# Moving key products and a shared expert chunk between stages of a two-layer transformer kernel

**Trace summary.** The page is one execution under the profiler, slowest core; times in us unless marked ns, Lnnn a source line. Parts: engine busy times, 40 slices in busy tenths (PEclk is TensorE's granted clock), DMA queues, the critical chain, the costliest instruction groups (busy, mean ns, idle before and its releaser), DMA issues.

```text
span 1180.8 us, 20741 instructions
## 1 busy us (share of the span) xinstructions
PE 1078.4 (91%) x7208; PEld 649.7 (55%) x7208; DVE 787.1 (67%) x1500; ACT 586.2 (50%) x1212; POOL 493.7 (42%) x868
## 2 busy tenths in 40 slices
PE   5899999999998598999978999898998999999997
PEld 3566675555554245777533454576775434545455
DVE  4899977888886331333576696687997465554655
ACT  2666637777778411333277546457784332121210
POOL 6999844666665255233225174473331000000001
PEclk8999999999999799999999999999999999999999
DMA  6965365555562122354513000121000000000000
GB/s 228 302 204 175 113 184 150 150 146 153 156 152 73 36 72 95 113 170 137 157 36 128 6 1 1 37 59 41 11 4 27 1 0 1 9 9 10 9 9 27
DMA packets 82315, 100.10 MB, mean 85 GB/s; under 512 B 13699, under 2 KB 69149, under 8 KB 81533
## 3 DMA queue, kind: packets, MB, share of 16 engines
q1 hardware_dynamic: 75491, 87.02, 25.6%
q0 software_dynamic: 3408, 9.34, 2.2%
q10 hardware_dynamic: 3314, 2.41, 0.6%
HBM read 59.57 MB, written 33.36 MB: 79 GB/s over the span
## 4 chain that ended last, share of the span: by engine, by line
PE 46%; DVE 7%; ACT 6%; DMA 3%; issue 3%; POOL 1%; POOLq 0%; ACTq 0%; DVEq 0%; SPq 0%
PE cps_h L3067 7%; PE cps_h L1675 4%; PE cps_h L2212 4%; DMA xrows<-c_xr,c_place_int 3%; PE cps_o L1694 3%; PE cps_h L3086 3%; DVE d_acc L2083 2%; PE cps_x L3100 2%; PE cps_t L2277 2%; PE cps_h L2698 2%; PE cps_x L3125 1%; PE cps_o L3125 1%; PE cps_t L3086 1%; PE cps_o L3086 1%; ACT e_kbd L2513 1%
## 5 line engine op out<-in xcount | busy, mean ns | idle before, releaser
L2829 POOL TENSOR_SCALAR f_rstd<-f_mv 128x1 f32<-128x1 f32 x16 | 3.8, 240 | 254.6 <-DVE f_mv L2981 254.5
L925 DVE TENSOR_REDUCE b_nm<-a_s 128x4 f32<-128x1024 f32 x64 | 78.1, 1221 | 33.6 <-PE a_s L1032 32.3
L2926 DVE TENSOR_TENSOR f_prod<-f_sg,f_kept 128x512 f32<-128x512 f32 (+1 forms) x48 | 33.2, 692 | 96.5 <-ACT f_kept L2857 92.6
L982 ACT ACTIVATE a_late<-a_qkv 128x512 f32<-128x512 f32 x128 | 76.3, 596 | 40.0 <-PE a_qkv L1080 39.4
L3067 PE MATMUL cps_h<-residT,w_f_w 128*128 128x512 f32 x176 | 82.5, 609 | 3.4 <-DVE f_inner L2963 1.9
L925 DVE TENSOR_REDUCE b_nm<-a_pt 128x4 f32<-128x1024 f32 x64 | 77.0, 1203 | 2.0 <-PE a_pt L1032 2.0
L982 ACT ACTIVATE a_late<-a_y 128x512 f32<-128x512 f32 x128 | 76.3, 596 | 1.9
L2851 ACT ACTIVATE f_sg<-cps_h 128x512 f32<-128x512 f32 (+1 forms) x24 | 14.3, 596 | 125.3 <-PE cps_h L3086 109.3
L1095 PE MATMUL a_o<-a_late,b_vt 128*32 128x256 f32 x1024 | 68.4, 385 | 5.8 <-ACT a_late L982 5.8
L1413 POOL DMA_INDIRECT routed<-c_out,c_target x39 | 37.5, 961 | 69.9 <-ACT c_out L1494 69.6
L2083 DVE SCALAR_TENSOR_TENSOR d_acc<-d_pad,d_cw,d_acc 128x512 f32<-128x512 f32 x72 | 58.4, 815 | 5.0 <-ACT d_acc L1984 3.3
(11 more groups left out here) (445 smaller groups left out, 2898.0 us busy)
## 6 DMA issues: line engine op xcount, KB each, us to landing
kparts<-a_rest SPq DMA_DIRECT2D x48, 192.0 KB, 3.9
a_rest<-a_rest SPq DMA_DIRECT2D x64, 128.0 KB, 3.0
xrows<-in_c_fill SPq DMA_DIRECT2D x13, 387.0 KB, 4.5
c_xrow<-xrows SPq DMA_DIRECT2D x39, 129.0 KB
c_back<-routed SPq DMA_DIRECT2D x16, 256.0 KB, 3.5
a_front<-kparts SPq DMA_DIRECT2D x12, 288.0 KB
a_front<-qparts SPq DMA_DIRECT2D x36, 96.0 KB
qparts<-b_xp SPq DMA_DIRECT2D x48, 64.0 KB, 2.7
```

The lines of the kernel that those rows point to most:

```text
L925: dve.tensor_reduce(nm[s % 2][:, 4 * n:4 * n + 4].rearrange("p (g h) -> p g h", h=2), s1[step % 2][:], AX.X, ALU.max, negate=True).then_in ...
L982: act.activation(pr[g % 8][:], s2[g % 2][:], ACT.Exp, scale=SCALE).then_inc(s2_out, 1)
L2926: dve.tensor_tensor(prod[n % 2][at], sg[n % 2][at], up, ALU.mult).then_inc(prod_done, 1)
```

**Starting point.**

| what | value |
|---|---|
| median of three runs | 1182.16 us |
| the profiled execution's own time | 1182.7 us |
| its span in the profile | 1180.8 us |
| TensorE busy | 1078.4 us (91%) |
| VectorE busy | 787.1 us (67%) |
| ScalarE busy | 586.2 us (50%) |
| GpSimd busy | 493.7 us (42%) |
| mean granted TensorE clock | 0.982 of full speed |
| scatter DMAs on the chain of waits | 10.1% of the stretch 330 to 720 us |

**Computes.**

```python
x = _layernorm(x + L0_attn(x))
x = _layernorm(x + L0_xattn(x, ctx_2048, ctx_2048, gamma))   # q, k, v are read as (B, D, L)
x = _layernorm(x + L0_ffn(x, Wr, Wg, Wu, Wd, Wsg, Wsu, Wsd))
x = _layernorm(x + L1_attn(x))
x = _layernorm(x + L1_xattn(x, ctx_2048, mask, ...))          # k = ctx_2048 @ wk.T
x = _layernorm(x + L1_ffn(x))

# L0_ffn: a shared expert for each token, and two of eight routed experts
shared = (silu(x @ Wsg.T) * (x @ Wsu.T)) @ Wsd.T              # 352 hidden
scores = softmax(x @ Wr.T); top 2 -> w_full
routed = sum over chosen e of w_full[e] * ((silu(x @ Wg[e].T) * (x @ Wu[e].T)) @ Wd[e].T)   # 176 hidden
```

**Patch.** Keys 0 to 4 are made at the end of the first cross attention: two behind step 142, three behind step 144, in banks and memory that are free there. ScalarE copies each out of PSUM and issues its store, and at its program's end waits for all these stores. The key weights are loaded over the values' weights. The shared expert's chunk 3 moves in front of the slots. Keys 5, 6 and 7 stand behind the slots. The keys between the shared expert's up and down are gone.

```diff
+    KEYS_STEP = {STEPS * (TILES + 2) - 2: (0, 1), STEPS * (TILES + 2): (2, 3, 4)}
...
         for s in range(TILES + 5):
+            if s == 3:
+                sp.wait_ge(rows_full, TILES)
+                sp.dma_start(wk[:], io["e_wk"]).then_inc(const, 16)
...
+    def keys_taken(act, j):
+        n = TILES + j
+        act.wait_ge(rows_full, n + 1)
+        act.activation(keys[j], key_bank[j % 4], ACT.Copy).then_inc(rows_out, 1)
+        act.wait_ge(rows_out, n + 1)
+        act.dma_start(k.keysT[:, j % 2, j // 2 * CHUNK:(j // 2 + 1) * CHUNK], keys[j]).then_inc(rows_kept, 16)
...
+            for j in KEYS_STEP.get(step, ()):
+                keys_taken(act, j)
+        act.wait_ge(rows_kept, 16 * (TILES + KEYS_EARLY))
...
+    def keys_turned(pe, j):
+        c, h = divmod(j, 2)
+        if j == 0:
+            pe.wait_ge(const, 48)
+            pe.wait_ge(s1_out, STEPS * TILES)
+        if j >= 4:
+            pe.wait_ge(rows_out, TILES + j - 3)
+        for kd in range(KD):
+            ins = pe.matmul(key_bank[j % 4], wk[:, kd, h * P:(h + 1) * P], k.ctxT[:, kd, c * CHUNK:(c + 1) * CHUNK],
+                            start=(kd == 0), stop=(kd == KD - 1))
         ins.then_inc(rows_full, 1)
...
             if n == TURN_AT and live(s - 4):
                 turn(s - 4)
+            for j in KEYS_STEP.get(step, ()):
+                keys_turned(pe, j)
...
+KEYS_EARLY, KEYS = 5, 2 * NCHUNK
...
# ScalarE, expert layer
-            for c in range(EARLY):
+            for c in range(NCHUNK):
                 for m in range(MS):
                     shared_silu(c, m)
-                    if c == 0 and m == 1:
-                        keys_taken(0)
-                        keys_taken(1)
-                keys_taken(2 + c)
-            keys_taken(5)
...
-            for c in range(EARLY, NCHUNK):
-                for m in range(MS):
-                    shared_silu(c, m)
             between(act, -1)
-            keys_taken(6)
-            keys_taken(7)
+            for j in range(KEYS_EARLY, KEYS):
+                keys_taken(j)
...
# VectorE, behind the slots
-            shared_product(EARLY, 0)
-            shared_product(EARLY, 1)
-            combine(0)
-            shared_product(EARLY, 2)
-            for h in range(1, 2 * EARLY - 2):
-                combine(h)
-            shared_sum(EARLY)
-            for h in range(2 * EARLY - 2, 2 * NCHUNK):
+            for h in range(2 * NCHUNK):
                 combine(h)
...
# TensorE, expert layer
             shared_up(0, 1)
-            pe.wait_ge(wk_in, 16)
-            make_keys(0)
-            make_keys(1)
             shared_up(0, 2)
-            for c in range(EARLY):
+            for c in range(NCHUNK):
                 if c >= 1:
                     for m in range(MS):
                         shared_up(c, m)
-                else:
-                    pe.wait_ge(placed, 2)
-                make_keys(2 + c)
                 shared_down(c)
-            make_keys(5)
...
-            for c in range(EARLY, NCHUNK):
-                for m in range(MS):
-                    shared_up(c, m)
-                shared_down(c)
-            make_keys(6)
-            make_keys(7)
+            for j in range(KEYS_EARLY, KEYS):
+                make_keys(j)
```

More of the change, by code:

```diff
@@ L715, in cross_attention @@
     ROWS_BETWEEN = 9
+    k.keysT = nc.dram_tensor("keysT", (P, 2, NTOK), F32, kind="Internal").ap()
     gamma, wv = sb("gamma", [P, 1]), sb("wv", [P, KD, D])
@@ L734, in cross_attention @@
         + [free.middle[:, G * D + n * D:G * D + (n + 1) * D] for n in range(2)] + [free.rest[:, at:at + D] for at in free.staging]
+    key_bank = [bank for half in (s_bank[:], pt_bank[:].rearrange("p (a b) c -> p a (b c)", a=2)) for bank in (half[:, 0, :], half[:, 1, :])]
+    wk, keys = wv, [free.middle[:, j * CHUNK:(j + 1) * CHUNK] for j in range(KEYS_EARLY)]
     rows_full, rows_out, rows_kept = sem("b_rows_full"), sem("b_rows_out"), sem("b_rows_kept")
@@ L1050, in values_natural @@
             ins = pe.matmul(values_ps[t], k.ctxT[:, kd, t * P:(t + 1) * P], wv[:, kd, :], start=(kd == 0), stop=(kd == KD - 1))
+        ins.then_inc(rows_full, 1)
+    def keys_turned(pe, j):
[8 more added lines that the diff above has]
+                            start=(kd == 0), stop=(kd == KD - 1))
         ins.then_inc(rows_full, 1)
@@ L1302, in layer0_experts @@
     E, F = NE, EF
-    MS, EARLY = 3, 3
+    MS = 3
     rows = [P, P, SHARED - 2 * P]
-    k.keysT = nc.dram_tensor("keysT", (P, 2, NTOK), F32, kind="Internal").ap()
     routed = nc.dram_tensor("routed", (2 * NTOK + XSLOTS * P, D), F32, kind="Internal").ap()
@@ L1332, in layer0_experts @@
         out, second, target = many(4, "out", [P, D]), many(2, "second", [P, 1]), [sb(f"target{v}", [P, 1], mybir.dt.uint32) for v in range(8)]
-        KEYS = 2 * NCHUNK
         ltT, wk, keys = sb("ltT", [P, CHUNK]), sb("wk", [P, KD, D]), many(KEYS, "keys", [P, CHUNK])
+        late_keys = {j: keys[0 if j == KEYS_EARLY else j] for j in range(KEYS_EARLY, KEYS)}
         acc, back = sb("acc", [P, TILES, D]), [many(2, f"back{n}", [P, TPC, D]) for n in range(2)]
@@ L1348, in layer0_experts @@
         shared_ps = o_ps[:].rearrange("p a (b n) -> p (a b) n", n=D)
-        key_bank = [x_ps[n] for n in (0, 0, 1, 0, 1, 0)] + t_ps
+        key_bank = [t_ps[j % 2] for j in range(KEYS)]
         wk_in, keys_full, keys_out, keys_kept = sem("c_wk_in"), sem("c_keys_full"), sem("c_keys_out"), sem("c_keys_kept")
@@ L1374, in keep_keys @@
             def keep_keys(j):
-                sp.wait_ge(keys_out, j + 1)
-                sp.dma_start(k.keysT[:, j % 2, j // 2 * CHUNK:(j // 2 + 1) * CHUNK], keys[j][:]).then_inc(keys_kept, 16)
+                sp.wait_ge(keys_out, j - KEYS_EARLY + 1)
+                sp.dma_start(k.keysT[:, j % 2, j // 2 * CHUNK:(j // 2 + 1) * CHUNK], late_keys[j][:]).then_inc(keys_kept, 16)
             sp.dma_start(wk[:], io["e_wk"]).then_inc(wk_in, 16)
@@ L1386, in sync @@
                 between(sp, s)
-                if s in range(24, 36, 2):
-                    keep_keys((s - 24) // 2)
             for v in range(4):
@@ L1400, in sync @@
                                  ).then_inc(back_in[h % 2], 16)
-            keep_keys(6)
-            keep_keys(7)
-            sp.wait_ge(keys_kept, 16 * KEYS)
+            for j in range(KEYS_EARLY, KEYS):
+                keep_keys(j)
+            sp.wait_ge(keys_kept, 16 * (KEYS - KEYS_EARLY))
         def gpsimd(gp, between):
@@ L1458, in keys_taken @@
             def keys_taken(j):
-                act.wait_ge(keys_full, j + 1)
-                act.activation(keys[j][:], key_bank[j][:], ACT.Copy).then_inc(keys_out, 1)
+                act.wait_ge(keys_full, j - KEYS_EARLY + 1)
+                act.activation(late_keys[j][:], key_bank[j][:], ACT.Copy).then_inc(keys_out, 1)
             act.wait_ge(lt_full, 1)
@@ L1600, in vector @@
                         shared_sum(c - 1)
-            shared_sum(EARLY - 1)
+            shared_sum(NCHUNK - 1)
             for i in range(XSLOTS + 3):
@@ L1637, in shared_up @@
                     pe.wait_ge(sprod, j - 1)
-                if c == EARLY and m < 2:
-                    pe.wait_ge(hT_out, XSLOTS)
                 for weight, bank in ((wsg, h_ps), (wsu, t_ps)):
@@ L1649, in shared_down @@
                     pe.wait_ge(acc_out, c)
-                if c == EARLY:
-                    pe.wait_ge(out_done, XSLOTS)
                 for t in range(TPC):
@@ L1661, in turn_x @@
                     pe.wait_ge(xT_out, s - 1)
-                else:
-                    pe.wait_ge(keys_out, 6)
                 for kd in range(KD):
@@ L1672, in up @@
                 else:
-                    pe.wait_ge(sprod, MS * EARLY)
+                    pe.wait_ge(sprod, MS * NCHUNK)
                 for kd in range(KD):
@@ L1691, in down @@
                 else:
-                    pe.wait_ge(acc_out, EARLY)
+                    pe.wait_ge(acc_out, NCHUNK)
                 for c in range(2):
@@ L1707, in make_keys @@
                 c, n = divmod(j, 2)
-                if 1 <= j < 6:
-                    pe.wait_ge(keys_out, j)
+                if j == KEYS_EARLY:
+                    pe.wait_ge(wk_in, 16)
+                    pe.wait_ge(hT_out, XSLOTS)
+                if j >= KEYS_EARLY + 2:
+                    pe.wait_ge(keys_out, j - KEYS_EARLY - 1)
                 for kd in range(KD):
@@ L1765, in tensor @@
                 between(pe, c)
-            pe.wait_ge(keys_out, KEYS)
+            pe.wait_ge(keys_out, KEYS - KEYS_EARLY)
     k.second = Programs(sync, gpsimd, scalar, vector, tensor), Left(h_ps, o_ps, t_all, t_ps, x_ps, sdown, rT_out, keys_kept, list(k.sems))
@@ L1930, in gpsimd @@
             gp.drain()
-            gp.wait_ge(left.keys_kept, 16 * 2 * NCHUNK)
+            gp.wait_ge(left.keys_kept, 16 * (KEYS - KEYS_EARLY))
             gp.wait_ge(dt_done, 1)
```

**Forecast.** The prediction took TensorE to bound both places. The norm's apply behind the slots coming 1.0 us later, plus 0.4 us of low clock, made 1.4 us: 1183.6 us, between 1180.4 and 1187.0.

**Effect.** Change in run time: +0.66%.

The changed kernel takes 1191.86 us (median of six runs, 1188.81 to 1193.65), against 1182.76 us for the kernel before in the same comparison. The ratio is 1.0066, with a 95% interval of 1.0038 to 1.0094: slower by about 7.8 us. The profiled execution took 1193.65 us, its span is 1191.8 us.

What follows compares the result with a forecast made beforehand.

Steps and rivals of the forecast that it cites:

- the five keys fit in the idle end of the cross attention: End of the cross attention: TensorE idles 9.55 us, five keys of 1.72 us take 8.6 us, and nothing starts earlier.
- the scatters hide TensorE's work before, and TensorE comes last after: Expert layer ahead of the slots: TensorE waits 3.26 us for rows before the change; afterwards TensorE is in front.
- the first slot would be 10.7 us later: Ahead of the slots: counted forward from 419.0, the first slot starts near 479.7, 10.7 us later.
- the slots would fill 3.4 us sooner: Start of the slots: without TensorE's idle the pipeline fills about 3.4 us sooner, so slots end 7.3 us later.
- the end of the slots would be partly hidden: Behind the slots: they end 7.3 us later, but the norm's apply moves only from 591.83 to 592.8, 1.0 us later.
- low clock behind the slots adds 0.4 us: Behind the slots: transposes at a low clock after a long idle add 0.4 us.
- The strongest way to the other side: Router's product: keys keep the clock up and halve its 3.61 us, giving back 2 us and more: 1180.5 us; no separate chance.

**Why the prediction was wrong.**

The forecast was 1183.6 us, 1.4 us slower, within 1180.4 and 1187.0. Measured was 1191.86, 7.8 us slower by the ratio. The direction was right; the size was off by more than a factor of five.

**The main cause of the slowdown** is the place of the shared expert's chunk 3. In front of the routed slots it makes TensorE, in place of the scatters, the last to be ready: the first slot's turn moves from 67.6 to 82.2 us after the router's first product. With the chunk alone put back behind the slots it is at 68.0 us, the last in-projection of the next stage moves from 338.6 to 330.4 (before: 329.5), and the kernel takes 1.0023 times the time before (0.9986 to 1.0061) instead of 1.0066. With the chunk not computed at all the last in-projection is at 324.9 and the ratio is 0.9925: in front the chunk costs 13.7 us by that mark and 16.7 by the ratios, of a length of 17.0; behind the slots 5.5 and 11.6. On one chip, 30 executions of three kernels with the chunk in front took 4.8 us more on average than 10 with it behind (95% interval 1.7 to 7.8). Behind the slots it hid in part under the last scatters, the loads back and the combining. The forecast had this cause, but too small.

**That the five keys fit in the idle end of the cross attention** held. From the first values' product to the router it takes 257.9 us, against 258.0.

**That the scatters hide TensorE's work before, and TensorE comes last after**, held. Before, TensorE waited 3.26 us for the first slot's rows; after, the trace shows no DMA wait there.

**That the first slot would be 10.7 us later** is the first step that failed: it was 14.6. The forecast counted forward from the shared expert's third pair of products and kept its start and its speed. But keys 0 and 1 had stood in the gap ahead of it. Without them TensorE idled 4.55 us, and the pair ran partly at 1.2 GHz (3.65 us for a product of 1.96), which cost 1.7 us: with filler in that gap the product kept its 1.96 us, and from it to the first slot it took 61.9 us instead of 63.6. The pair also began 1.1 us later after the router, as the turn of the router's output and the product behind it ran at the low clock (1.11 us against 0.66, and 3.47 against 1.88). This part can't be put down to the change: of six executions whose program is the same up to there, three had 1.11 us and three 0.65 or 0.66. The remaining 1.1 us is rounding: with its wait a chunk takes 17.17 us from down to down (the trace has the downs at 422.61 and 439.78 us), not 16.9, four times. The forecast's own terms also disagree: it named six keys or 10.3 us as taken out, with which the first slot would come at 476.5 us, but its 479.7 lets only the four keys' 6.9 us go that stood behind the third pair. The other two only left a gap of their own length. The page "TensorE: Matmul & The Clock Gate" of the Trainium skill, under "HAM oscillation — how this bites in real kernels", describes bursts that start at the lower clock after a long idle; the gap agrees: after 4.53 to 4.55 us of idle the product took 3.25 to 3.73 us in all four traces that have it, while each down behind a wait of 1.40 us in front of the slots kept its 5.46 us.

So taking the keys out of the front gave nothing. With the chunk in front and the keys left where they had been, the first slot was at 81.3 us after the router and the kernel at ratio 1.0048 (1.0012 to 1.0083), no slower than the whole change. Six products of 1.72 us had filled waits; three waits of 1.40, the gap, the slow pair and the late start of the pair took their place.

**That the slots would fill 3.4 us sooner** without the idle held: from the first turn to the third up it takes 4.2 us instead of 7.7.

**That the end of the slots would be partly hidden** held in mechanism and nearly in size. The apply came 15.3 us after the slots' end, 15.0 were forecast. Of the 11.2 us by which the slots ended late 5.4 were absorbed (5.9 forecast), so the miss in front came through almost in full.

**That low clock behind the slots adds 0.4 us** is the second step that failed. For the turns it was right (from the first apply to the first in-projection 4.2 us instead of 3.7), but it ended there. After 10.7 us of idle the first three in-projections of the next stage took 3.57, 3.60 and 3.30 us; in the kernel before only the first was slow (3.26, then 1.98). They alternate with turns and copies, so each delay counts: 3.3 us by the time-step product. What this is worth could not be had back: with 8.75 us of filler in the idle the three took 1.98 us each, but the clock fell right behind them, and the last in-projection was only 0.5 us earlier. Nor does the idle decide alone: in the four traces with over 10 us of idle there 11 of the 12 in-projections were slow (3.1 to 3.8 us), in the four without it (the kernel before, the chunk behind with and without filler in front, the filler behind) 3 of 12.

The terms: 1.4 us forecast, 3.9 more in front, 0.5 less absorbed, 3.3 of low clock: 9.1 us, which is the last in-projection's delay.

**The strongest way to the other side**, that the keys at the end of the cross attention keep the clock up until the router's product, did not happen in the profiled execution: the product took 3.65 us against 3.61. In the other five traces with these keys it took 3.20 to 3.64, so at most 0.4 of the 2 us.

What stays open: in the profiled execution 6.2 us more were lost between the last in-projection and the final stage, at a granted clock of 0.50 to 0.66. That loss also shows in executions with the chunk behind (4.8 us), with the chunk left out (4.5), with filler behind the slots (4.4) and with all keys as before (3.0); with filler in the gap it was 0.0 with the chunk in front and 1.5 with it behind. So it does not go with the chunk's place; why it comes, and whether the change makes it more frequent, was not measured. Also open is the rest of the slowdown with the chunk behind: 1.0023 cannot be told from 1.

**What to carry to other kernels.**

Filler work between dependent products is not free to remove: count what it covers, the waits and the clock, before its length is booked as a gain. Work moved ahead of a stage whose start a DMA chain holds back costs nothing only up to the slack (3.26 us here), and all of its length beyond. Behind the stage the same work may hide under the chain that collects its results, so look at which chain ends last on either side of the stage.

**What the runs showed of the hardware that was not expected.**

- In the changed kernel the granted clock was 0.50 to 0.66 in three of the four stretches of 5 us from 757 to 777 us, with TensorE busy for 5.00 of 5.00 us in two of them, and after idle times no longer than 1.79 us. The kernel before ran the same instructions, with the same idle times, at 1.00. Part 1 of "TensorE: Matmul & The Clock Gate" in the Trainium skill ties the lower level to idle time; the trace does not agree here.
- The lower-clock stretch behind the slots moved when filler was put in: the in-projections rose to full clock and the product 17 us after the first of them fell to half (3.64 us against 1.92), with no idle over 1.5 us in between.
- Executions of one kernel differ by more than the effects of some edits: the kernel before ran between 1178.25 and 1196.99 us in 31 executions on one chip. Marks counted from a fixed instruction told the edits apart where medians could not. Each mark is of one execution, though, and the clock alone moves it: the product behind the router's turn took 3.47 to 3.62 us in three traces of the same instructions and 1.88 in three others.
